# The factors of two layer norms moved from VectorE to GpSimd, with new step orders for all engines

### What does this kernel compute?

```python
def _layer_norm(z, a, b, eps=0.001):
    mu = jnp.mean(z, axis=-1, keepdims=True)
    sigma = jnp.std(z, axis=-1, keepdims=True, ddof=1)
    return (z - mu) / (sigma + eps) * a + b
...
for l in range(L):
    m_left = jnp.einsum('bsh,oh->bso', h, W_left[l])
    m_right = jnp.einsum('bsh,oh->bso', h, W_right[l])
    u_left = jnp.einsum('bih,bjh->bij', h, m_left) / temper
    u_right = jnp.einsum('bih,bjh->bij', h, m_right) / temper
    u = u_left * adj_tri + u_left * diag_mask + u_right * jnp.swapaxes(adj_tri, 1, 2)
    delta_exp_u = jnp.exp(u) * adj
    attention = delta_exp_u / (jnp.sum(delta_exp_u, axis=2, keepdims=True) + 1e-10)
    h_lin = jnp.einsum('bsh,oh->bso', h, W_lin[l]) + b_lin[l]
    ctx = jnp.matmul(attention, h_lin)
    h = jax.nn.relu(_layer_norm(ctx, ln_a[l], ln_b[l]))
...
x = _layernorm(x + _L0_gnn_ref(...), axis=-1)
x = _layernorm(x + _L1_gnn_ref(...), axis=-1)
```

### What was edited?

The three VectorE instructions of a factor are gone, and GpSimd makes the whole factor: the square root, its scaling by a constant tile, the sum with den, the reciprocal as a power of minus one, the negated mean and its product with the factor. The constant tiles are filled once. The step lists of all five engines are laid out anew, and some units of TensorE's output use other PSUM banks.

```diff
--- before.py
+++ after.py
@@ -58,7 +58,7 @@
         w_hi = sb("w_hi", [P, len(MATS), HC, H], F32R)
         w_lo = sb("w_lo", [P, len(MATS), HC, H], F32R)
         ident = sb("ident", [P, P])
-        power = sb("power", [P, 2, NT])
+        power = sb("power", [P, 4, NT])
         a_col = sb("a_col", [P, HC])
         b_col = sb("b_col", [P, HC])
         a_row = sb("a_row", [P, H])
@@ -250,7 +250,9 @@
         b_stat = sem("ctx_stats")
         b_aggr = sem("ctx_stats_joined")
         b_std = sem("ctx_std")
+        b_big = sem("ctx_std_unbiased")
         b_stde = sem("ctx_std_plus_eps")
+        b_neg = sem("ctx_mean_negated")
         b_fac = sem("ctx_factor")
         b_off = sem("ctx_offset")
         z_ready = sem("ctx_normalised")
@@ -280,40 +282,40 @@
         AHEAD = {("S", 0), ("S", 1), ("F", 0), ("F", 1)}
         ORDERS = {
             "sp": [
-                ("AT",), ("V",), ("XT",), ("store",), ("QK", 0), ("adj",), ("QK", 1), ("QK", 2),
+                ("AT",), ("store",), ("QK", 0), ("adj",), ("QK", 1), ("V",), ("XT",), ("QK", 2),
             ],
             "pe": [
-                ("V",), ("T", 0), ("T", 1), ("S", 2), ("S", 3), ("PV", 0), ("AT",), ("PV", 1), ("ht", 0), ("S", 4),
-                ("XT",), ("m", 0, 0), ("S", 5), ("lin", 0), ("S", 6), ("T", 2), ("T", 3), ("m", 0, 1), ("S", 7),
-                ("m", 0, 2), ("R", 0), ("u", 0, 0), ("PV", 2), ("PV", 3), ("u", 0, 1), ("T", 4), ("u", 0, 2),
-                ("T", 5), ("S", 8), ("QK", 0), ("PV", 4), ("ctx", 0), ("T", 6), ("T", 7), ("PV", 5), ("S", 9),
-                ("PV", 6), ("T", 8), ("PV", 7), ("S", 10), ("ht", 1), ("S", 11), ("QK", 1), ("m", 1, 0), ("lin", 1),
-                ("m", 1, 1), ("S", 0), ("R", 1), ("T", 9), ("m", 1, 2), ("u", 1, 0), ("PV", 8), ("T", 10),
-                ("u", 1, 1), ("u", 1, 2), ("S", 1), ("T", 11), ("PV", 9), ("QK", 2), ("R", 2), ("PV", 10),
-                ("PV", 11), ("ctx", 1), ("O",),
+                ("T", 0), ("V",), ("ht", 0), ("T", 1), ("S", 2), ("S", 3), ("m", 0, 0), ("AT",), ("PV", 0),
+                ("PV", 1), ("XT",), ("S", 4), ("S", 5), ("lin", 0), ("T", 2), ("m", 0, 1), ("S", 6), ("T", 3),
+                ("m", 0, 2), ("S", 7), ("u", 0, 0), ("PV", 2), ("PV", 3), ("R", 0), ("u", 0, 1), ("u", 0, 2),
+                ("T", 4), ("S", 8), ("QK", 0), ("T", 5), ("ctx", 0), ("PV", 4), ("T", 6), ("T", 7), ("PV", 5),
+                ("S", 9), ("S", 10), ("PV", 6), ("PV", 7), ("T", 8), ("S", 11), ("ht", 1), ("QK", 1), ("m", 1, 0),
+                ("lin", 1), ("R", 1), ("T", 9), ("m", 1, 1), ("m", 1, 2), ("S", 0), ("u", 1, 0), ("PV", 8),
+                ("T", 10), ("S", 1), ("u", 1, 1), ("u", 1, 2), ("PV", 9), ("T", 11), ("QK", 2), ("PV", 10),
+                ("PV", 11), ("R", 2), ("ctx", 1), ("O",),
             ],
             "act": [
-                ("V",), ("T", 0), ("T", 1), ("zc",), ("AT",), ("ht", 0), ("XT",), ("m", 0, 0), ("S", 2), ("S", 3),
-                ("lin", 0), ("T", 2), ("T", 3), ("m", 0, 1), ("S", 4), ("S", 5), ("m", 0, 2), ("OV", 0), ("T", 4),
-                ("S", 6), ("u", 0), ("T", 5), ("e", 0), ("QK", 0), ("S", 7), ("S", 8), ("T", 6), ("T", 7), ("z", 0),
-                ("T", 8), ("ht", 1), ("H", 0), ("S", 9), ("m", 1, 0), ("S", 10), ("QK", 1), ("lin", 1), ("OV", 1),
-                ("m", 1, 1), ("S", 11), ("T", 9), ("m", 1, 2), ("H", 1), ("T", 10), ("u", 1), ("T", 11), ("e", 1),
-                ("QK", 2), ("OV", 2), ("H", 2), ("S", 0), ("S", 1),
+                ("zc",), ("T", 0), ("V",), ("ht", 0), ("T", 1), ("AT",), ("XT",), ("m", 0, 0), ("S", 2), ("S", 3),
+                ("lin", 0), ("T", 2), ("T", 3), ("m", 0, 1), ("S", 4), ("m", 0, 2), ("OV", 0), ("S", 5), ("S", 6),
+                ("u", 0), ("T", 4), ("e", 0), ("T", 5), ("QK", 0), ("S", 7), ("T", 6), ("T", 7), ("S", 8), ("z", 0),
+                ("T", 8), ("ht", 1), ("S", 9), ("S", 10), ("m", 1, 0), ("QK", 1), ("H", 0), ("lin", 1), ("OV", 1),
+                ("T", 9), ("S", 11), ("m", 1, 1), ("m", 1, 2), ("T", 10), ("T", 11), ("u", 1), ("H", 1), ("e", 1),
+                ("QK", 2), ("OV", 2), ("S", 0), ("H", 2), ("S", 1),
             ],
             "dve": [
-                ("zc",), ("V",), ("T", 0), ("T", 1), ("S", 2), ("S", 3), ("ht", 0), ("S", 4), ("XT",), ("F", 2),
-                ("residual",), ("m", 0, 0), ("S", 5), ("F", 3), ("lin", 0), ("S", 6), ("N", 0), ("F", 4),
-                ("m", 0, 1), ("T", 2), ("store",), ("T", 3), ("F", 5), ("S", 7), ("m", 0, 2), ("F", 6), ("OV", 0),
-                ("u", 0), ("T", 4), ("S", 8), ("F", 7), ("e", 0), ("T", 5), ("QK", 0), ("ctx", 0), ("T", 6),
-                ("z", 0), ("T", 7), ("S", 9), ("F", 8), ("S", 10), ("ht", 1), ("S", 11), ("T", 8), ("m", 1, 0),
-                ("F", 9), ("N", 1), ("QK", 1), ("F", 10), ("lin", 1), ("OV", 1), ("m", 1, 1), ("S", 0), ("T", 9),
-                ("m", 1, 2), ("F", 11), ("T", 10), ("u", 1), ("N", 2), ("T", 11), ("F", 0), ("e", 1), ("QK", 2),
-                ("OV", 2), ("S", 1), ("ctx", 1), ("O",), ("F", 1), ("LN",),
+                ("T", 0), ("V",), ("ht", 0), ("T", 1), ("S", 2), ("S", 3), ("residual",), ("S", 4), ("m", 0, 0),
+                ("XT",), ("store",), ("F", 2), ("S", 5), ("lin", 0), ("F", 3), ("T", 2), ("N", 0), ("T", 3),
+                ("F", 4), ("m", 0, 1), ("S", 6), ("S", 7), ("m", 0, 2), ("F", 5), ("OV", 0), ("u", 0), ("S", 8),
+                ("T", 4), ("e", 0), ("F", 6), ("T", 5), ("F", 7), ("ctx", 0), ("QK", 0), ("T", 6), ("F", 8),
+                ("T", 7), ("S", 9), ("S", 10), ("S", 11), ("N", 1), ("ht", 1), ("m", 1, 0), ("F", 9), ("F", 10),
+                ("QK", 1), ("lin", 1), ("T", 8), ("OV", 1), ("m", 1, 1), ("F", 11), ("m", 1, 2), ("T", 9), ("S", 0),
+                ("u", 1), ("T", 10), ("T", 11), ("F", 0), ("N", 2), ("e", 1), ("QK", 2), ("OV", 2), ("S", 1),
+                ("ctx", 1), ("O",), ("F", 1), ("LN",),
             ],
             "pool": [
-                ("affine",), ("S", 2), ("S", 3), ("AT",), ("S", 4), ("residual",), ("S", 5), ("S", 6), ("S", 7),
-                ("keep",), ("e", 0), ("S", 8), ("ctx", 0), ("S", 9), ("S", 10), ("H", 0), ("S", 11), ("S", 0),
-                ("e", 1), ("H", 1), ("H", 2), ("S", 1), ("O",), ("ctx", 1),
+                ("affine",), ("S", 2), ("residual",), ("S", 3), ("S", 4), ("S", 5), ("AT",), ("keep",), ("S", 6),
+                ("e", 0), ("S", 7), ("S", 8), ("ctx", 0), ("S", 9), ("S", 10), ("S", 11), ("H", 0), ("S", 0),
+                ("e", 1), ("H", 1), ("H", 2), ("S", 1), ("ctx", 1), ("O",),
             ],
         }
 
@@ -322,7 +324,7 @@
             return STAGE["N" if step in AHEAD else STAGE_OF[step[0]]]
 
 
-        A_BANK = {"XT0": 2, "XT1": 3, "QK0": 1, "QK1": 3, "QK2": 2, "V0": 0, "V1": 1, "O0": 2, "O1": 1, "AT": 2, "R0": 0, "R1": 1, "R2": 0,
+        A_BANK = {"XT0": 2, "XT1": 3, "QK0": 1, "QK1": 0, "QK2": 0, "V0": 0, "V1": 1, "O0": 0, "O1": 3, "AT": 3, "R0": 3, "R1": 1, "R2": 3,
                   **{f"S{h}": h % 2 for h in range(HEADS)}, **{f"P{h}": 2 + h % 2 for h in range(HEADS)},
                   **{f"H{c}": 4 for c in range(HC)}}
         FREED = {"XT0": (xtl_s, 2, 1), "XT1": (xtl_s, 2, 2), "AT": (at_done, 1, 1)}
@@ -922,24 +924,6 @@
 
         @block.vector
         def _(dve):
-            def factors(t, l, first):
-
-
-                dve.wait_ge(b_std, at(t, 2, l + 1))
-
-                dve.scalar_tensor_tensor(out=sden[:, :], in0=std_b[:, :], scalar=(H / (H - 1.0)) ** 0.5,
-                                         in1=den[:, :], op0=ALU.mult, op1=ALU.add).then_inc(b_stde, 1)
-                if l == 1:
-                    dve.wait_ge(z_ready, at(t, 4, 2))
-                elif not first:
-                    dve.wait_ge(z_ready, at(t - 1, 4, 4))
-                dve.wait_ge(b_stde, at(t, 2, l + 1))
-                dve.reciprocal(zfac[:, :], sden[:, :]).then_inc(b_fac, 1)
-                dve.wait_ge(b_fac, at(t, 2, l + 1))
-                dve.scalar_tensor_tensor(out=zoff[:, :], in0=stat_b[:, :, 6], scalar=-1.0, in1=zfac[:, :],
-                                         op0=ALU.mult, op1=ALU.mult).then_inc(b_off, 1)
-
-
             dve.memset(r32(bias_row[:, :]), 0.0).then_inc(s_bsel, 1)
             dve.memset(r32(bias_of[:, :]), 0.0).then_inc(s_bsel, 1)
             dve.wait_ge(s_bsel, 2)
@@ -1131,12 +1115,6 @@
                         wait_apart(dve, b_stat, at(t, 4, 2 * l + 2))
                         for n in range(NT):
                             dve.bn_aggr(stat_b[:, n, 6:8], stat_b[:, n, 0:6]).then_inc(b_aggr, 1)
-                    if name == "z":
-                        wait_apart(dve, c_den, at(t, 4, 2))
-                        factors(t, 0, first)
-                    if name == "zc":
-                        wait_apart(dve, c_den, at(t, 4, 4))
-                        factors(t, 1, False)
                     if name == "residual":
                         dve.wait_ge(res_kept, at(t, 1, 1))
                         for n in range(NT):
@@ -1170,7 +1148,9 @@
```

(20 more changed lines are left out.)

### Where does the old version spend its time?

How to read it: one execution, slowest core, us unless ns; L and a number is a source line. 1 busy time by engine, 2 the same in 40 slices (tenths; PEclk the granted TensorE clock), 3 DMA queues, 4 the chain that set the end, 5 groups by cost and what they waited for, 6 DMA issues and landing times.

```text
span 2127.3 us, 49799 instructions
## 1 busy us (share of the span) xinstructions
PE 2037.9 (96%) x14454; PEld 1976.3 (93%) x14454; DVE 1720.6 (81%) x5228; ACT 1292.2 (61%) x3423; POOL 929.4 (44%) x1483
## 2 busy tenths in 40 slices
PE   6799999999999999999999999999999999999985
PEld 5799999999999999999999999999999999999984
DVE  4678888888888888888888888888888888888863
ACT  3566666666665666665666665666666566666542
POOL 2234544434444434444444444444444443444431
PEclk8799999999999999999999999999999999999987
DMA  5322222322221232222232222232222223222200
GB/s 154 100 60 69 62 61 50 76 72 61 65 63 46 75 76 59 69 62 58 58 76 64 69 62 59 52 76 70 63 63 63 47 76 76 57 69 56 56 7 15
DMA packets 141391, 136.90 MB, mean 64 GB/s; under 512 B 22564, under 2 KB 141352, under 8 KB 141352
## 3 DMA queue, kind: packets, MB, share of 16 engines
q1 hardware_dynamic: 139912, 135.24, 25.2%
q10 hardware_dynamic: 1440, 1.18, 0.3%
HBM read 48.24 MB, written 12.58 MB: 29 GB/s over the span
## 4 chain that ended last, share of the span: by engine, by line
PE 43%; issue 23%; DVE 17%; POOL 11%; ACT 2%; SPq 1%; DVEq 1%; POOLq 0%; DMA 0%; ACTq 0%
PE bank L538 6%; PE bank L539 6%; PE bank L543 6%; PE bank L528 4%; PE bank L529 4%; PE bank L530 4%; PE bank L614 4%; POOL um L1229 3%; DVE prob L1008 3%; POOL half_sum L1202 2%; DVE m_lo L1092 2%; PE bank L691 2%; DVE pt_lo L1044 2%; POOL quarter_sum L1207 2%; PE bank L640 2%
## 5 line engine op out<-in xcount | busy, mean ns | idle before, releaser
L1202 POOL TENSOR_TENSOR half_sum<-prob 128x256 f32<-128x256 f32 x384 | 290.5, 756 | 295.6 <-DVE nmax L1008 281.2
L810 ACT ACTIVATE prob<-prob,nmax 128x256 f32<-128x256 f32 x768 | 379.9, 498 | 19.9 <-POOL half_sum L1202 19.9
L1207 POOL TENSOR_TENSOR quarter_sum<-half_sum 128x128 f32<-128x128 f32 x384 | 184.8, 481 | 348.7 <-DVE asum L1015 330.6
L538 PE MATMUL bank<-h_hi,w_hi 128*128 128x256 f32 x1152 | 301.2, 290 | 12.2 <-DVE m_lo L1092 8.6
L1008 DVE CUSTOM_DVE_ANT_0 prob<-bank,adj_in 128x256 f32<-128x256 f32 x768 | 288.8, 415 | 5.6 <-issue 1.8
L539 PE MATMUL bank<-h_hi,w_lo 128*128 128x256 f32 x1152 | 292.2, 283 | 0.0
L1044 DVE TENSOR_TENSOR pt_lo<-bank,pt_hi 128x512 fp32r<-128x512 f32 x384 | 259.3, 682 | 5.0 <-ACT pt_hi L822 4.0
L822 ACT ACTIVATE pt_hi<-bank 128x512 fp32r<-128x512 f32 x384 | 220.8, 592 | 53.6 <-PE bank L624 43.0
L889 ACT ACTIVATE m_hi<-bank 128x512 fp32r<-128x512 f32 x192 | 114.8, 598 | 212.5 <-PE bank L543 144.6
L538 PEld LDWEIGHTS bank<-h_hi,w_hi 128*128 128x128 f32 x1152 | 218.7, 190 | 20.7 <-DVE m_lo L1092 15.8
L624 PE MATMUL bank<-ident,prob 128*128 128x128 f32 x1536 | 218.5, 275 | 4.4 <-ACT prob L810 4.4
(11 more groups left out here) (154 smaller groups left out, 5888.5 us busy)
## 6 DMA issues: line engine op xcount, KB each, us to landing
stack<-qk_part SPq DMA_DIRECT2D x1122, 64.0 KB, 2.0
xin<-in_x_dram SPq DMA_DIRECT2D x32, 384.0 KB, 4.1
x<-in_x_dram SPq DMA_DIRECT2D x32, 384.0 KB, 3.1
out_dram<-cz SPq DMA_DIRECT2D x32, 384.0 KB, 4.5
adj_in<-in_adj_dram SPq DMA_DIRECT2D x32, 256.0 KB, 2.6
um<-in_adj_dram SPq DMA_DIRECT2D x32, 256.0 KB, 2.6
prob<-in_L_gnn_Wq_dram SPq DMA_DIRECT2D x3, 192.0 KB, 2.4
prob<-in_L_gnn_Wk_dram SPq DMA_DIRECT2D x2, 192.0 KB, 4.4
```

Source lines behind the costliest of these rows:

```text
L538: pe.matmul(o, lh, rh, start=k == 0, stop=False)
L810: act.activation(p, p, ACT.Exp, bias=nmax[:, h, n:n + 1], scale=-1.0, accum_out=esum[:, h, n:n + 1]).then_inc(s_exp, 1)
L1202: pool.tensor_tensor(half_sum[:, :, :], scores[:, :, 0:N // 2], scores[:, :, N // 2:N], ALU.add).then_inc(s_half, 1)
L1207: pool.tensor_tensor(quarter_sum[:, :, :], half_sum[:, :, 0:N // 4], half_sum[:, :, N // 4:N // 2], ALU.add).then_inc(s_fold, 1)
```

### What were the times without the change?

| | |
|---|---|
| median of 3 runs | 2127.93 us (2125.78 to 2131.29) |
| profiled execution | 2129.02 us, its span 2127.3 us |
| TensorE (PE) busy | 2037.9 us, 96% of the span |
| VectorE (DVE) busy | 1720.6 us, 81% |
| ScalarE (ACT) busy | 1292.2 us, 61% |
| GpSimd (POOL) busy | 929.4 us, 44% |
| mean granted TensorE clock | 0.982 |

### Did it help?

Change in run time: +2.7%.

The changed kernel took 2186.11 us (median of 3 runs, 2184.75 to 2186.6) where the kernel before took 2127.93 us: a ratio of 1.0273, 95% interval 1.0253 to 1.0294. It is 58 us slower, and lies outside the range that was forecast.

The account below looks back on a forecast made before the run. The prediction took TensorE to bound the kernel, busy 197.80 of 200 us in the steady part. From 2128 us it took 7 for the wait before the score matmuls and added 2 for the drain: 2123 us, range 2108 to 2139.

Parts of the forecast that it names:

- What bounds the kernel: TensorE in the steady part, busy 197.80 of 200 us; any order of steps can give back only some 0.7 us a turn.
- The cost of a factor pass: On GpSimd, five more instructions against three VectorE ones of about 0.17 us removed: each pass about 1.1 us longer.
- In steady turns TensorE has other work meanwhile: In steady turns TensorE was to have other work during the 1.1 us longer factor pass; only the drain was charged.
- The new orders were taken as harmless: Across the step lists, waits other than the v_both wait were to be reshuffled, perhaps as many new as removed.
- The drain: At the kernel's end, two longer factor passes of the last element lie on the chain: plus 2 us.
- The wait before the score matmuls: First transposes of h and T 1 placed between V and S 2: the v_both wait mostly goes, saving 5 to 9 us.
- The strongest way to end slower: Longer GpSimd chain delays score folds and exp; transposes of prob wait 0.4 us every turn, giving about 2140 us.

### Why was the prediction wrong?

The forecast was 2123 us, range 2108 to 2139; the kernel took 2186.11 us against 2127.93.

**The cause in short.** The main cause is a collision that the new step orders bring about. Affine (two GpSimd instructions on each half of the layers' result, 1.0 us each) starts in the moment in which VectorE starts LN (the two instructions that finish the first norm), and LN's instructions take 1157 ns each instead of 476, with TensorE waiting for them. With one added wait that holds affine back behind LN, and nothing else changed, the kernel took 2146.9 us: about 37 of the 58 us were gone.

**What bounds the kernel: right, but its reserve was read too small.** TensorE is the limit. That all orders together could win only 0.7 us a turn was read from the busy time of matmuls, 197.80 of 200 us. The weight loads in the same window were busy 192.54 us, so 2.4 us a turn stood idle there; how much of it could be won no run shows, as none was faster than the kernel before. The other side of a busy TensorE was not drawn: new waits go almost whole into the time. In the changed kernel 1.8 us a turn of them, net, made a turn 1.65 us longer.

**The cost of a factor pass: nearly right in size.** It was expected 1.1 us longer on GpSimd, where its own terms (four small operations at 0.2 us and a power at 0.69, less three VectorE instructions of 0.17) add up to 1.0. From the end of the statistics to the start of ScalarE's cz it went from 1.48 us (633.40 to 634.88) to 2.76 (646.95 to 649.71), 1.3 longer. A small add or multiply took 0.19 us, as estimated.

**"In steady turns TensorE has other work meanwhile": the step that failed.** It put the longer pass at nothing in every steady turn and charged it only to the drain. With the factors on GpSimd but the old step orders the kernel took 2178.7 us, and TensorE's weight loads waited 1.67 us in every turn before the transposes of layer 0's result; with the layer 0 factor back on VectorE in the same orders that wait was gone and the time 2139.15 us. In the changed kernel the wait there is 0.81 us a turn. The rows of the kernel before hid this: no wait stood at those transposes, but no row said by how little. Its timeline did:

```profile
634.88 1.24 ACT L917 ACTIVATE cz<-bank,factors_of 128x384 f32<-128x384 f32 x2 [0.68 <-DVE factors_of L939]
...
636.08 0.82 PE L691 MATMUL bank<-ident,cz 128*128 128x128 f32 x6
```

ScalarE wrote the two halves of cz from 634.88 to 636.12 us, and the transposes that read them began at 636.08. The first half was done some 0.6 us before (an estimate: half of ScalarE's 1.24 us), so the slack was 0.6 us at most, against 1.3 us added.

**The new orders were taken as harmless: the main cause of the loss was missed.** The prediction's sum had only small waits reshuffled, as many new as removed. The new orders put the layer 1 factor ahead of the first norm's power on GpSimd, so that affine, which needs that factor, is ready to start when LN is. The transposes of x, moved up to stand right behind the transposes of head 0 and V, waited for LN: 13.6 us of weight loads in 13 turns where there had been none. The added wait brought LN to 477 ns, that wait to 0.4 us and the turn from 64.88 to 63.63 us. It also took the wait for VectorE's part of V away, 4.9 us in 800, as that part comes behind LN.

The Trainium skill ("SBUF — State Buffer", section "Who interferes with whom") states that a tensor_scalar of VectorE in a two-port mode and a GpSimd instruction exclude each other, and that whichever issues first holds the other up. The trace agrees with that: affine starts at 681.96 us and LN at 682.03, and LN's pair lasts 2.24 us, until 0.21 us behind the end of affine's second instruction, where it lasts 0.87 with affine held back. In which mode LN's instructions ran no row shows.

**The rest.** Of the other 21 us the experiments show these parts: the longer layer 0 pass (0.8 us a turn at the transposes), and waits that the new step lists bring, for the low part of a layer's exponentials before they are multiplied into its result (2.7 to 10.4 us in 13 turns) and for the attention's row factors, which TensorE transposes (none to 7.2). Against them stand gains: the wait before the h_hi matmuls fell from 6.7 us to 0.4, and the wait for pt_lo, the low part of the transposed exponentials, fell from 9.7 to 2.2. The second gain was lost in each kernel of new orders whose VectorE again waited for GpSimd's square root (8.9 to 11.4 us in 800). With affine held back and the layer 0 factor on VectorE behind the transposes of head 6 the new orders took 2139.72 us, still 12 above the kernel before. No kernel had the new orders with both factors on VectorE, so what the orders cost without the move is not shown.

**The drain: too small.** It was to cost 2 us more. In the traces the 31 turns from the first LN to the last hold 50.8 us of the loss, and the stretch from the last LN to the end grew from 69.1 to 74.1 us, 5.0 more. Which waits make up the 5.0 was not taken apart.

**The wait before the score matmuls: too large, and put down to the wrong cause.** The new place of the first transposes was to save 5 to 9 us there. The matmuls' wait fell from 9.4 to 6.1 us over the run, and that of their weight loads hardly at all (7.6 and 7.5 us in 13 turns). With both factors moved or only that of layer 1, and the old step orders, the weight loads' wait fell to 3.5 us in 800, which points to the VectorE step taken from in front of V as what shortened it; in the changed kernel the slow LN took that back.

**The strongest way to end slower: the right side, another mechanism, too small.** It had the score folds (GpSimd's additions that shorten the rows of scores) delayed behind the longer GpSimd chain, for 2140 us. The folds kept their length (756 to 737 and 481 to 477 ns), and the weight loads of the transposes that stand behind them waited 1.3 us in 13 turns, against 1.8 before.

### What carries over to other kernels?

Where one engine is busy 99% of a turn, as here, taking work off another one that has slack gained nothing; the question is how late its result may be. Read that from the timeline, as the distance between the producer's end and the consumer's start: a wait of zero in the table of waits can stand beside a slack of 0.6 us. When an order is laid out anew, look at which large VectorE and GpSimd instructions come to stand side by side. Here a better place for a small chain started a neighbour early enough to slow a critical instruction more than twofold, and a single wait on the less urgent engine took that back.

### What did the runs show of the hardware?

A GpSimd tensor_tensor of 128x2 took 0.19 us and a power of the same size 0.69 us, against 0.17 us for VectorE's reciprocal of it. VectorE's tensor_scalar of 128x384 from SBUF to SBUF took 476 ns beside an idle GpSimd or one of its 128x2 instructions, and 1157 ns when each of its two instances began beside a GpSimd multiply or add of 1.0 us; the second of a pair ended 0.21 us behind the GpSimd instruction beside it. The GpSimd instructions themselves stayed at about 1.0 us (1066 ns median for the multiply, 1009 before). With affine held back GpSimd waited about 1.1 us a turn for LN (14.1 us in 13 turns), and the kernel still gained 37 us.
